# Two transformer layers on one core: small products by column quarters, three transfers issued by ScalarE, new orders in the second attention

## The chip, the core and the metric

The kernel runs on one core of a Trainium2 chip. Its engines work beside each other and meet by semaphores: TensorE (PE in the profile, its weight loads PEld), VectorE (DVE), ScalarE (ACT), GpSimd (POOL) and SyncE (SP), which issues transfers. The metric is the device time of one execution in microseconds (us), the median of several.

## What is computed

There are 32 sequences of 256 tokens with 256 channels, and one condition vector of 256 channels for each sequence. All is in fp32.

```python
# layer 0
ss1, ss2 = cond @ film1_w + film1_b, cond @ film2_w + film2_b     # scale, shift
h = rmsnorm(x) * (1 + scale1) + shift1
x = x + softmax(Q(h) K(h)^T / 16) V(h) @ proj_w + proj_b          # one head of 256
h = rmsnorm(x) * (1 + scale2) + shift2
x = x + gelu(h @ w1 + b1) @ w2 + b2                               # 256 -> 1024 -> 256
# layer 1
shift_a, scale_a, gate_a, shift_m, scale_m, gate_m = split(silu(cond) @ w_ada + b_ada)
k, q, v = split((layernorm(x) * (1 + scale_a) + shift_a) @ w_qkv)  # 16 heads of 16
x = x + gate_a * (softmax(q k^T / 16) v @ w_proj + b_proj)
x = x + gate_m * (gelu((layernorm(x) * (1 + scale_m) + shift_m) @ w1 + b1) @ w2 + b2)
```

## The kernel before

**Phases.** The residual of all sequences stays on the chip. Four phases follow each other: A (attention of layer 0, to about 255 us), B (its MLP, to about 617), C (attention of layer 1, to about 1232) and D (its MLP). In each phase every engine has a stream of its own. It is written as a loop over the sequences in which an iteration does one step of several sequences at once.

**Tables and orders.** What an engine does in an iteration stands in a table: `T_PE`, `T_ACT`, `T_DVE`, `T_POOL` and `T_SP` give each task a number t. `schedule` (L226) turns it into a skew, int(t/16), and a place, t mod 16: the task is done for the sequence that many iterations back, and an iteration's tasks are done in the order of their places. `run_pipeline` (L82) spells out the iterations 0 to 9 (`PEEL`), then runs a hardware loop of two iterations a pass, then spells out five more to empty the pipeline. An engine's order is fixed; a task that has to wait holds all tasks behind it. Tasks that are done once stand in `LATE_*` (phase A, spread over its first iterations) and `NEXT_*` (the first steps of the next phase, placed into the end of this one; 512 and up, that is iteration 32 and later).

**Main products.** A weight or an activation in fp32 is split into a high and a low part, and `mm3` (L210, the matmul on L216) makes a product from three. That is why hi_ and lo_ steps on ScalarE and VectorE precede each product.

**A sequence in C.** Statistics (stats on VectorE, L354 to L366; root and xhat on POOL, L372 to L392) and a turn: VectorE's turn (L279) writes blocks, "turn out" (L285) sends them to DRAM, "turn back" (L290) brings them back with channels on partitions. hi_h (ScalarE, L311) and lo_h (VectorE, L319) split the result for the products k, q and v (L216). hi_k, hi_q (L1644, L1648) and lo_k, lo_q (L1655, L1659) split their results, and SP's k and q (L1690) place them for the heads, z (L1683) having cleared a row. For each of eight pairs of heads, S (L1750) makes scores for the row maximum, max (VectorE, L1762); ms, mt (L1968 to L1977) and SP's md (L2102) put the maxima into the operands of ST (L1788), the scores with keys on partitions, on which exp (ScalarE, L1896) works. AV (L1806, four a sequence, tiles of 32 columns) multiplies by the values, which vout (L1922) has laid out. Y0 and Y1 (ScalarE, L1902, L1907), Y1a and Y1b (TensorE, L1816), nY1a and nY1b (VectorE, L1987, L1994: the division), Y2 (TensorE, L1824), hi_y (ScalarE, L1913, L1914) and lo_y (POOL, L2053) lead to the projection PR (L216); out0 and out1 (VectorE, L2004) apply the gate, and res and xb (POOL, L2073, L2066) add to the residual. "gates" (L2107) loads the gate of a sequence.

**What sets the order around it.** There is one bank for S and one for ST. So S of a pair waits for the maximum of the pair before (`e_max`), and ST of a pair waits for the exponential of the pair before (`e_exp`). TensorE's order in an iteration of C is, with the sequences' skews left out: S0 Y1a k ST2 S1 AV0 ST3 S2 Y1b v Y2 ST4 S3 q ST5 S4 AV1 ST6 S5 PR ST7 S6 AV2 ST0 S7 AV3 ST1. ScalarE's is Y0 exp7 exp0 exp1 Y1 exp2 exp3 hi_k vout exp4 hi_y hi_q exp5 hi_h exp6. VectorE's is stats nY1b max2 lo_k max3 ms0 mt0 max4 lo_q0 lo_q1 max5 lo_h0 out0 max6 out1 max7 lo_h1 ms1 max0 mt1 nY1a turn max1. SP's is q1, turn back, k0, md0, q0, z1, gates, k1, md1, turn out, z0. POOL's is root, xhat, lo_y, res, xb.

**Small products.** In A, between the products of the first sequences, TensorE makes the modulation of the later phases from the 32 condition vectors: film2 (4 pieces) and ada (4 pieces) by `modulation` (L486), with the weights on the side of 128 columns and the 32 vectors as what streams, then "mlp shift" (8 pieces, `shift_bias`, L198), the product of B's shift with the first MLP weight. The results have channels on partitions, 32 columns each. `gate_products` (L667) already puts the vectors on the side of the tile's columns. VectorE adds biases (`late_modulation`, `add_biases`). In B, layer 1's preparation does the same for D's shift in iteration 5 (32 matmul instructions, L198) and adds the biases in iteration 6.

Of the kernel before, what the change touches and what calls it, by code (L numbers as in the profile page):

```python
# [27 lines left out]
PEEL = 10  # L28
# [53 lines left out]
def run_pipeline(eng, n_seq, max_skew, iteration, first=0, tail=0):  # L82

    for i in range(first, PEEL):
        iteration(Seq(None, i))
    with eng.Fori(PEEL // UNROLL, (n_seq - tail) // UNROLL) as j:
# [12 lines left out]
def build(nc, a, out, mod_dram):  # L99
# [7 lines left out]
    assert TH == 2 and KT == 2 and HT == 8 and NB % UNROLL == 0  # L107
# [25 lines left out]
    with semaphores, root:  # L133
# [67 lines left out]

        def x_at(seq):
            return xv[:, seq.pair, seq.par]
# [28 lines left out]
        def run_tasks(eng, order, tasks, before=lambda name, b: None, once=(), first=0, taken=()):  # L232
# [9 lines left out]
            run_pipeline(eng, NB, MAX_SKEW, it, first)  # L242
# [208 lines left out]
        def phase_l0_attention(mlp, start):  # L451
            with ExitStack() as st:
# [39 lines left out]
                def add_bias(eng, bank, slot, dst, b, lo, norm_w):  # L492

                    for t in range(KT):
                        src, o = bank[:, (slot + t) * NB:(slot + t + 1) * NB], dst[:, t * NB:(t + 1) * NB]
# [155 lines left out]
                def film2_products(eng, n):  # L651
# [4 lines left out]
                ADA_COLS = (0, 1, 2, 3, 6, 7, 8, 9)  # L656

                def ada_products(eng, n):
# [16 lines left out]
                def mlp_shift(eng, n):  # L675
                    eng.wait_ge(s_gate, 3)
                    mlp.shift_products(eng, pmod, 0, shift0m, (n,))

                GAPS = (2.5, 8, 12, 15)
                LATE_PE = {f"film2 {n}": 16 * 3 + GAPS[n] for n in range(4)} | {  # L680
                    f"ada {n}": 16 * 4 + GAPS[n] for n in range(4)} | {"gates 0": 16 * 5 + 8, "gates 1": 16 * 5 + 12} | {
                    f"mlp shift {n}": 16 * (6 + (n + 1) // 4) + GAPS[(n + 1) % 4] for n in range(HT)}
                LATE_DVE = {"modulation": 16 * 5 + 1, "gate sums": 16 * 5 + 15, "mlp bias": 16 * 9 + 2,
                            "w1 lo0": 16 * 8 + 13.5, "w1 lo1": 16 * 9 + 13.5}
                LATE_ACT = {f"w1 hi{n}": 16 * (6 + n) + 12 for n in range(3)} | {
# [12 lines left out]
                def late_modulation(eng):  # L698
# [4 lines left out]
                    eng.wait_ge(s_mod, 4)  # L703
                    for slot, (dst, b, lo, norm_w) in enumerate((
                            (scale0m, b_film2, 0, n2), (shift0m, b_film2, 2, None),
                            (shift1a, b_ada, 0, None), (scale1a, b_ada, 2, None),
                            (shift1m, b_ada, 6, None), (scale1m, b_ada, 8, None))):
                        ins = add_bias(eng, pmod, 2 * slot, dst, b, lo, norm_w)
# [22 lines left out]
                w_m, w_vp = sb("w_m", [P, KT * D]), sb("w_vp", [P, KT * D])  # L731
                cond, orow = sb("cond", [NB, D]), sb("orow", [NB, D])
# [17 lines left out]
                def tensor(eng):  # L750
# [44 lines left out]
                    def attend(b):  # L795
# [12 lines left out]
                    late = {f"film2 {n}": lambda b, n=n: film2_products(eng, n) for n in range(4)} | {  # L808
                        f"ada {n}": lambda b, n=n: ada_products(eng, n) for n in range(4)} | {
                        f"gates {g}": lambda b, g=g: gate_products(eng, g) for g in range(2)} | {  # L810
# [1408 lines left out]
```

## Time and profile before

| | us |
|---|---|
| median of three runs | 1572.08 |
| lowest, highest | 1571.24, 1575.51 |
| span of the profiled execution | 1576.2 |
| TensorE busy in it | 1528.6 |
| VectorE busy | 1307.5 |
| ScalarE busy | 869.0 |
| GpSimd busy | 388.4 |

The profile is of one execution. A timeline lists instructions with start and duration, and in brackets the idle time of the engine ahead of it and what ended that idle time. The windows view gives the busy time of each engine in a stretch. The chain of waits goes back from the last instruction, at each step to what released it. Matmuls overlap, and their ends are modelled, so what a product costs is read from its start to the start of the next.

### The profile page before, as it was taken

What the parts mean: (1) busy time and instruction counts of PE and PEld (TensorE: products, weight loads), DVE (VectorE), ACT (ScalarE), POOL (GpSimd) and SP (SyncE); (2) the same over time, 40 slices, a digit from 0 to 9 for tenths busy, and PEclk for the clock granted to TensorE, in tenths of its full rate; (3) what the DMA queues carried; (4) which work ended last, traced back from release to release, by engine and by line L of the source; (5) the groups of instructions that cost most, each with busy time, mean ns of one, the idle gap of its engine ahead of it and who ended that gap; (6) DMA issues with size and microseconds to landing.
All of it is one profiled execution on the core that took longest, in us unless ns stands there. A gap on an engine that the chain in (4) does not pass through costs nothing.

```text
span 1576.2 us, 42177 instructions
## 1 busy us (share of the span) xinstructions
PE 1528.6 (97%) x14186; PEld 1373.0 (87%) x14186; DVE 1307.5 (83%) x2950; ACT 869.0 (55%) x1781; POOL 388.4 (25%) x525
## 2 busy tenths in 40 slices
PE   8999999999999998899999999999998999999999
PEld 7999998999999998677777777777775999999999
DVE  4788888777777787799999999999985888888886
ACT  3566664444444453566677766677665344444443
POOL 2343332010000013234344344443323200000000
PEclk9999999999999999899999999999998999999999
DMA  5700001211111111444344444443431233222332
GB/s 156 240 20 20 20 20 56 82 44 47 47 51 42 53 48 56 138 134 140 125 137 143 130 137 129 134 144 128 137 121 53 84 101 97 94 97 93 100 100 68
DMA packets 167665, 148.56 MB, mean 94 GB/s; under 512 B 24529, under 2 KB 146449, under 8 KB 167585
## 3 DMA queue, kind: packets, MB, share of 16 engines
q1 hardware_dynamic: 167424, 147.47, 29.3%
q8 instruction: 48, 0.79, 0.2%
q0 software_dynamic: 160, 0.04, 0.1%
q14 instruction: 33, 0.26, 0.1%
HBM read 62.61 MB, written 32.41 MB: 60 GB/s over the span
## 4 chain that ended last, share of the span: by engine, by line
PE 76%; issue 6%; DVE 5%; SPq 4%; DMA 4%; ACT 4%; DVEq 0%; ACTq 0%; POOL 0%; POOLq 0%
PE bank L216 58%; PE bank L1788 5%; PE bank L1806 4%; PE bank L1750 3%; ACT C_probs L1896 2%; DMA m_h_lo<-turned 2%; SPq L2102 2%; SPq L1690 2%; PE bank L1816 1%; PE bank L413 1%; PE bank L791 1%; DMA turned<-N_blocks 1%; PE bank L486 1%; PE bank L198 1%; DMA N_back<-turned 1%
## 5 line engine op out<-in xcount | busy, mean ns | idle before, releaser
L1896 ACT ACTIVATE C_probs<-bank 128x1024 f32<-128x1024 f32 x256 | 263.0, 1027 | 151.5 <-PE bank L1788 151.2
L1762 DVE TENSOR_REDUCE C_negmax<-bank 128x4 f32<-128x1024 f32 x248 | 303.6, 1224 | 30.4 <-PE bank L1750 24.1
L1127 ACT ACTIVATE D_g<-bank,D_bias 128x256 f32<-128x256 f32 x256 | 107.4, 472 | 198.2 <-PE bank L216 198.2
L1127 ACT ACTIVATE B_g<-bank,B_bias 128x256 f32<-128x256 f32 x256 | 107.4, 471 | 196.9 <-PE bank L216 196.8
L372 POOL TENSOR_TENSOR m_small<-m_small,consts 128x2 f32<-128x2 f32 x64 | 48.0, 750 | 592.0 <-DVE m_small L366 308.0
L1788 PEld LDWEIGHTS bank<-C_qs,C_kx 64*128 64x128 f32 x1024 | 77.9, 186 | 94.2 <-ACT C_probs L1896 61.2
L1788 PE MATMUL bank<-C_qs,C_kx 64*128 64x256 f32 x1024 | 130.3, 332 | 19.9 <-ACT C_probs L1896 19.8
L216 PE MATMUL bank<-B_wt_w_hi,B_g_lo 128*128 128x256 f32 x512 | 143.2, 280 | 3.7 <-DVE B_g_lo L1137 3.4
L216 PE MATMUL bank<-D_wt_w_hi,D_g_lo 128*128 128x256 f32 x512 | 141.8, 277 | 1.5 <-DVE D_g_lo L1137 1.5
L216 PE MATMUL bank<-m_h_hi,D_wt_w_lo 128*128 128x256 f32 x512 | 142.2, 278 | 0.8 <-DVE m_h_lo L432 0.8
L216 PE MATMUL bank<-m_h_hi,D_wt_w_hi 128*128 128x256 f32 x512 | 142.0, 277 | 0.0
L216 PE MATMUL bank<-m_h_lo,D_wt_w_hi 128*128 128x256 f32 x512 | 141.9, 277 | 0.0
L216 PE MATMUL bank<-m_h_hi,B_wt_w_lo 128*128 128x256 f32 x512 | 141.7, 277 | 0.0
L216 PE MATMUL bank<-B_wt_w_lo,B_g_hi 128*128 128x256 f32 x512 | 141.6, 276 | 0.0
L216 PE MATMUL bank<-B_wt_w_hi,B_g_hi 128*128 128x256 f32 x512 | 141.5, 276 | 0.0
L216 PE MATMUL bank<-D_wt_w_lo,D_g_hi 128*128 128x256 f32 x512 | 141.4, 276 | 0.0
L216 PE MATMUL bank<-D_wt_w_hi,D_g_hi 128*128 128x256 f32 x512 | 141.4, 276 | 0.0
L216 PE MATMUL bank<-m_h_lo,B_wt_w_hi 128*128 128x256 f32 x512 | 141.4, 276 | 0.0
L216 PE MATMUL bank<-m_h_hi,B_wt_w_hi 128*128 128x256 f32 x512 | 141.4, 276 | 0.0
L1806 PE MATMUL bank<-C_probs,C_vaug 128*32 128x256 f32 x2048 | 139.2, 390 | 0.0
L1750 PE MATMUL bank<-C_kx,C_qs 64*128 64x256 f32 x1024 | 115.9, 304 | 4.3 <-DVE m_xhat L1762 2.4
L1135 DVE CAST B_g_hi<-B_g 128x512 fp32r<-128x512 f32 x128 | 56.4, 440 | 65.6 <-ACT B_g L1127 65.1
(268 smaller groups left out, 4820.3 us busy)
## 6 DMA issues: line engine op xcount, KB each, us to landing
C_qs<-C_q_hi SPq DMA_DIRECT2D x128, 128.0 KB
C_kx<-C_k_hi SPq DMA_DIRECT2D x128, 128.0 KB, 2.6
C_qs<-C_q_lo SPq DMA_DIRECT2D x64, 128.0 KB
C_kx<-C_k_lo SPq DMA_DIRECT2D x64, 128.0 KB, 2.7
C_gbc<-mod_rows SPq DMA_DIRECT2D x32, 256.0 KB, 3.4
D_gbc<-mod_rows SPq DMA_DIRECT2D x32, 256.0 KB, 3.3
turned<-N_blocks SPq DMA_DIRECT2D x31, 256.0 KB, 2.0
N_back<-turned SPq DMA_DIRECT2D x124, 64.0 KB, 2.0
```

Of the source, the lines that this page charges most:

```text
L198: ins = eng.matmul(psum[:, col:col + NB], w.raw[:, k * w.N + c0:k * w.N + c0 + P], shift[:, k * NB:(k + 1) * NB], start=k == 0, stop=k == ...
L216: last = eng.matmul(out_ap, l, r, start=start and i == 0 and k == 0, stop=stop and i == n - 1 and k == 2, skip_group_check=skip)
L372: self.e_rstd.by(eng.tensor_tensor(self.rstd[:, :], self.var[:, :], neghalf[:, :], ALU.pow))
L1127: ins = eng.activation(o, p, func, bias=per_seq(bias1, 2 * u + d, b))
L1135: e_ghi.by(eng.tensor_copy(g_hi[u][:, :], g[u][:, :]))
L1690: eng.dma_start(half(stacked, b, w, slot), qk[f"{name}_{part}"][:, w * S:(w + 1) * S].bitcast(F32))\
L1750: ins = eng.matmul(spair[:, (e * TH + qh) * S:(e * TH + qh + 1) * S], qs[b.par][rows, t * S + qh:(t + 1) * S:TH], kx[b.par][rows, t * S:(t ...
L1762: e_max.by(eng.tensor_reduce(m4[:, :, :, j], spair[:, :].rearrange("p (e q k) -> p e q k", e=2, q=TH), AX, ALU.max, negate=True))
L1788: ins = eng.matmul(stpair[:, (e * TH + kh) * S:(e * TH + kh + 1) * S], kx[b.par][rows, t * S + kh * P:t * S + (kh + 1) * P], qs[b.par][row ...
L1806: ins = eng.matmul(ybank[32 * j:32 * j + 32, (g % 2) * S:(g % 2 + 1) * S], vaug[b.par][:, v0:v0 + 32], probs[h // 2 % NP][:, p0:p0 + S], s ...
L1896: e_exp.by(eng.activation(probs[t % NP][:, :], stpair[:, :], ACT.Exp, scale=scl))
L2102: eng.dma_start(half(qs, b, w, ROW_MAX)[:, :, quad * n:(quad + 1) * n], mT[w][p0:p0 + 16, :].bitcast(F32)).then_inc(s_md[w][b.par], 16)
```

## The change

**Small products.** A new helper `by_batch` puts the condition vectors (128 x 32) on the side of the tile's columns, in four groups of 32 columns; each group takes its own quarter of the weight's columns, and the result has sequences on partitions. film2, ada and mlp shift are one burst of eight matmuls each (16 instructions). ScalarE copies the result to `batch_rows` ("mod copy", "mlp copy"), and TensorE turns it back to channels on partitions ("mod T", three transposes; "mlp T", two). In A the bursts stand in iterations 3, 4 and 7, modulation on VectorE moves from place 1 to place 8 of iteration 5, the gates from iteration 5 to 6. In B the copy and the transposes stand in iteration 6 and `add_biases` in 7.

**The loop of C** begins after eight spelled-out iterations in place of ten (`C_PEEL`).

**ScalarE issues** turn out, turn back and the gates in C; SP keeps z, k, q and md.

**All orders of C are new.** TensorE's: ST7 Y1a AV2 S7 ST0 AV3 S0 ST1 k S1 ST2 Y1b AV0 S2 ST3 v Y2 ST4 S3 q S4 ST5 AV1 S5 ST6 PR S6. ScalarE's: exp0 Y1, turn out, exp1 hi_k exp2, gates, turn back, exp3 vout hi_y exp4 hi_q exp5 hi_h exp6 Y0 exp7. VectorE's: max6 turn max7 lo_h1 ms1 max0 mt1 nY1a max1 stats nY1b max2 lo_k max3 ms0 mt0 max4 lo_q0 lo_q1 max5 lo_h0 out0 out1. POOL's: lo_y root xhat xb res. SP's: md1 z0 k0 md0 q0 z1 k1 q1. Of the once-only tasks at C's end, D's root2 goes from ahead of the 31st sequence's lo_y to behind it, up1 to up3 are spread between the last pairs, lo1 goes an iteration later, and the third turn and D's gates move back on SP.

```diff
-PEEL = 10
+PEEL, C_PEEL = 10, 8
...
+        def by_batch(eng, bank, col, n, w, width, chunks, act):
+            for k in range(KT):
+                for j, lo in enumerate(chunks):
+                    ins = eng.matmul(bank[j * NB:(j + 1) * NB, col:col + n], act[:, k * NB:(k + 1) * NB],
+                                     w[:, k * width + lo:k * width + lo + n], start=k == 0, stop=k == KT - 1,
+                                     skip_group_check=True)
+            return ins
+        def by_channel(eng, bank, src, n):
+            for c in range(0, n, P):
+                ins = eng.transpose(bank[:, c:c + P], src[:, c:c + P], ident[:, :])
+            return ins
...
-                    modulation(eng, w_film2, 2 * D, (n,), condT, pmod, n)
+                    by_batch(eng, pmod, 0, P, w_film2, 2 * D, [j * P for j in range(4)], condT)
...
-                    modulation(eng, w_ada, 6 * D, ADA_COLS[2 * n:2 * n + 2], actT, pmod, 4 + 2 * n).then_inc(s_mod, 1)
+                    by_batch(eng, pmod, P, D, w_ada, 6 * D, ADA_CHUNKS, actT).then_inc(s_mod, 1)
+                def copy_modulation(eng):
+                    eng.wait_ge(s_mod, 1)
+                    eng.activation(batch_rows[:, :], pmod[:, 0:P + D], ACT.Copy).then_inc(s_mod, 1)
+                def turn_modulation(eng):
+                    eng.wait_ge(s_mod, 2)
+                    by_channel(eng, pmod, batch_rows, P + D).then_inc(s_mod, 1)
...
+                LATE_PE = {"film2": 16 * 3 + 8, "ada": 16 * 4 + 8, "mod T": 16 * 5 + 2.5, "gates 0": 16 * 6 + 2.5,
+                           "gates 1": 16 * 6 + 8, "mlp shift": 16 * 7 + 2.5, "mlp T": 16 * 7 + 15}
+                LATE_DVE = {"modulation": 16 * 5 + 8, "gate sums": 16 * 6 + 15, "mlp bias": 16 * 9 + 2,
...
+                by_batch(eng, psum, 0, 2 * P, w.raw, w.N, [2 * j * P for j in range(4)], shift).then_inc(w.s_read, 1)
...
+                T_ACT = {"turn out": 21.123, "turn back": 24.784, "hi_h": 29.096, "hi_k": 39.392, "hi_q": 43.562,
+                         "vout": 58.564, "exp0": 67.459, "exp1": 70.934, "exp2": 71.622, "exp3": 73.485,
+                         "exp4": 74.749, "exp5": 75.88, "exp6": 77.482, "Y0": 79.452, "exp7": 79.959, "Y1": 84.914,
+                         "gates": 88.446, "hi_y": 90.734}
...
-                NEXT_POOL = {"D root": 533, "D root1": 548, "D root2": 564, "D w2 lo0": 567, "D w2 lo1": 567.5, "D w2 lo2": 568,
+                NEXT_POOL = {"D root": 522.009, "D root1": 534.813, "D w2 lo0": 569.154, "D root2": 573.814,
...
+                             "turn out": lambda b: turn.send(eng, b),
+                             "turn back": lambda b: turn.fetch(eng, b),
+                             "gates": lambda b: load_gates(eng, b),
```

## Rows read from the trace of the kernel before

**Rows 1.** Windows: stretch, us, busy us per engine, clock, DMA share, GB/s.

```profile
88.00:235.00 147.00, 146.44 (x1256) 145.15 (x1257) 130.92 (x361) 100.01 (x269) 49.88 (x70) 1.00 0.07 20
350.00:550.00 200.00, 200.00 (x1766) 199.96 (x1765) 154.54 (x369) 84.76 (x201) 15.06 (x20) 1.00 0.15 49
770.00:1130.00 360.00, 353.57 (x3765) 267.01 (x3762) 333.21 (x661) 255.19 (x421) 145.07 (x200) 1.00 0.42 135
1191.10:1233.80 42.70, 34.33 (x291) 26.26 (x290) 23.47 (x44) 21.84 (x39) 16.39 (x17) 0.84 0.12 38
```

**Rows 2.** TensorE's timeline, C: start us, us, operation [idle before <-releaser].

```profile
848.87 0.51 PE L1788 MATMUL bank<-C_qs,C_kx 64*128 64x256 f32 x4 [0.36 <-ACT C_probs L1896]
...
851.12 0.51 PE L1788 MATMUL bank<-C_qs,C_kx 64*128 64x256 f32 x4
...
851.79 1.07 PE L1806 MATMUL bank<-C_probs,C_vaug 128*32 128x256 f32 x16
852.86 0.50 PE L1788 MATMUL bank<-C_qs,C_kx 64*128 64x256 f32 x4
...
853.66 1.07 PE L1806 MATMUL bank<-C_probs,C_vaug 128*32 128x256 f32 x16
...
862.49 0.51 PE L1788 MATMUL bank<-C_qs,C_kx 64*128 64x256 f32 x4
...
863.24 0.39 PE L216 MATMUL bank<-a_h_hi,C_wt_q_lo 128*128 128x256 f32 x1
```

**Rows 3.** TensorE's timeline: the projection's first product, sequences 0 and 27.

```profile
668.10 0.39 PE L216 MATMUL bank<-C_wt_proj_hi,C_y_lo 128*128 128x256 f32 x1
...
1155.23 0.39 PE L216 MATMUL bank<-C_wt_proj_hi,C_y_lo 128*128 128x256 f32 x1
```

**Rows 4.** Timeline of ScalarE ahead of the ST at 848.87.

```profile
847.05 0.85 ACT L1648 ACTIVATE C_q_hi<-bank,C_bias_q 128x256 fp32r<-128x256 f32 x2
847.76 1.05 ACT L1896 ACTIVATE C_probs<-bank 128x1024 f32<-128x1024 f32 x1
```

**Rows 5.** Timeline of TensorE, the start of phase C.

```profile
635.53 0.80 PE L1788 MATMUL bank<-C_qs,C_kx 64*128 64x256 f32 x4 [6.03 <-ACT C_probs L1896]
```

**Rows 6.** Chain of waits in A and B: start us, us, what.

```profile
40.39 0.36 PE bank L486 x4
...
44.07 0.81 PE bank L486 x8
...
45.35 0.43 PE bank L413 x4
...
309.91 3.49 PE bank L198 x32
```

**Rows 7.** Timeline of TensorE in A, around one burst of 32-column tiles.

```profile
55.63 0.39 PE L216 MATMUL bank<-a_h_hi,A_q_lo 128*128 128x256 f32 x1 [0.69 <-DVE A_q_lo L858]
...
57.23 1.05 PE L667 MATMUL bank<-A_w_ada,A_actT 128*32 128x256 f32 x4
58.21 0.39 PE L216 MATMUL bank<-A_v_hi,A_pT_lo 128*128 128x256 f32 x1
58.43 0.28 PE L216 MATMUL bank<-A_v_lo,A_pT_hi 128*128 128x256 f32 x1
```

**Rows 8.** Timeline of SP's queue: the three orders moved.

```profile
852.56 0.34 SPq L2107 DMA_DIRECT2D C_gbc<-mod_rows  x1
...
859.57 0.37 SPq L285 DMA_DIRECT2D turned<-C_blocks  x1
...
863.07 0.50 SPq L290 DMA_DIRECT2D m_h_lo<-turned  x1
```

**Rows 9.** Timelines of POOL and TensorE, the end of phase C.

```profile
1213.35 0.70 POOL L372 TENSOR_TENSOR m_small<-m_small,consts 128x2 f32<-128x2 f32 x1 [15.38 <-DVE m_small L366]
...
1215.42 0.55 PE L216 MATMUL bank<-C_wt_proj_hi,C_y_lo 128*128 128x256 f32 x1 [2.48 <-POOL C_y_lo L2053]
```

More of the change, by code:

```diff
@@ L79, in wait, with run_pipeline @@
             eng.wait_ge(self.sem, seq.num * self.per + self.base + k)
-def run_pipeline(eng, n_seq, max_skew, iteration, first=0, tail=0):
-    for i in range(first, PEEL):
+def run_pipeline(eng, n_seq, max_skew, iteration, first=0, tail=0, peel=PEEL):
+    for i in range(first, peel):
         iteration(Seq(None, i))
-    with eng.Fori(PEEL // UNROLL, (n_seq - tail) // UNROLL) as j:
+    with eng.Fori(peel // UNROLL, (n_seq - tail) // UNROLL) as j:
         for u in range(UNROLL):
@@ L230, in schedule, with run_tasks @@
             return [(int(t // SLOTS), n) for t, n in sorted(tasks, key=lambda task: task[0] % SLOTS)]
-        def run_tasks(eng, order, tasks, before=lambda name, b: None, once=(), first=0, taken=()):
+        def run_tasks(eng, order, tasks, before=lambda name, b: None, once=(), first=0, taken=(), peel=PEEL):
             def it(i):
@@ L673, in gate_sums, with mlp_shift @@
                     eng.tensor_tensor(gates, pmod[0:NB, :], b_gate[:, :], ALU.add).then_inc(s_gate, 1)
-                def mlp_shift(eng, n):
+                def mlp_shift(eng):
                     eng.wait_ge(s_gate, 3)
[L677 to L683, printed above, removed]
+                    mlp.shift_products(eng, pmod, shift0m)
+                LATE_PE = {"film2": 16 * 3 + 8, "ada": 16 * 4 + 8, "mod T": 16 * 5 + 2.5, "gates 0": 16 * 6 + 2.5,
+                           "gates 1": 16 * 6 + 8, "mlp shift": 16 * 7 + 2.5, "mlp T": 16 * 7 + 15}
+                LATE_DVE = {"modulation": 16 * 5 + 8, "gate sums": 16 * 6 + 15, "mlp bias": 16 * 9 + 2,
                             "w1 lo0": 16 * 8 + 13.5, "w1 lo1": 16 * 9 + 13.5}
-                LATE_ACT = {f"w1 hi{n}": 16 * (6 + n) + 12 for n in range(3)} | {
+                LATE_ACT = {"mod copy": 16 * 4 + 13.5, "mlp copy": 16 * 7 + 7} | {f"w1 hi{n}": 16 * (6 + n) + 12 for n in range(3)} | {
                     "w2 hi0": 16 * 6 + 5.5, "w2 hi1": 16 * 6 + 15, "w2 hi2": 16 * 7 + 5.5, "w2 hi3": 16 * 7 + 15,
@@ L1565, in phase_l1_attention @@
                 PAIRS = range(NT)
-                T_PE = {"k": 31.427, "q": 39.777, "S0": 47.014, "S1": 49.045, "S2": 50.555, "v": 51.681,
[4 rows of a table removed]
-                T_ACT = {"hi_h": 31.465, "hi_k": 39.929, "hi_q": 42.206, "vout": 56.131, "exp0": 67.08, "exp1": 67.093,
-                         "exp2": 68.512, "exp3": 71.344, "exp4": 72.226, "exp5": 79.134, "exp6": 79.775, "Y0": 81.441,
-                         "exp7": 82.356, "Y1": 83.803, "hi_y": 88.581}
-                T_DVE = {"stats": 0.622, "turn": 14, "lo_h0": 24.331, "lo_h1": 25.442, "lo_k": 34.476,
[4 rows of a table removed]
@@ L1885, in tensor @@
                     v_tok(FIRST)
[L1886 removed]
+                    run_tasks(eng, schedule(0, T_PE, NEXT_PE), tasks, before, once=NEXT_PE, taken=TAKEN, peel=C_PEEL)
                 def scalar(eng):
```

122 lines of the change are left out of this document (68 added, 54 removed), and 16 rows, old and new, of tables (T_DVE, T_PE).

## The prediction

> **What bounds the kernel now.** I read the windows first, since each phase has its own limit. In phases A (past its start) and B TensorE has no gap: 146.44 us busy of 147 and 200.00 of 200 [rows 1]. There a matmul taken off TensorE is worth its full time, and work on any other engine is free until it makes TensorE wait. In phase C it is 353.57 of 360, VectorE 333.21, ScalarE 255.19. That stretch holds 20 sequences, so TensorE shows 17.68 us a sequence, VectorE 16.66 and ScalarE 12.76. TensorE's figure is too high as a floor, because a matmul that waits for a part of its input is drawn longer. So I read next one sequence in TensorE's own order. A pair ST+S costs 0.67 us from its start to the next product where nothing is late (851.12 to 851.79), and 0.80 (852.86 to 853.66) to 0.75 (862.49 to 863.24) where S stands behind a row maximum of VectorE [rows 2]. Four of the eight pairs are long in this way, by 0.13, 0.19, 0.19 and 0.08 us, 0.59 together; the first and the last are shown. Once a sequence ST stands idle for 0.36 us until an exponential is ready [rows 2]. The steady step, from 668.10 to 1155.23 us in 27 sequences, is 487.13/27 = 18.04 us [rows 3]. So 18.0 - 0.36 - 0.59 = 17.05 us is TensorE's own work, and the rest, near 0.95, is a matter of order. The late exponential is explained by ScalarE's queue: hi_q (two instructions, 0.85 us from 847.05) stands directly ahead of the exponential that begins at 847.76, and the ST that waits goes off when that one has ended [rows 2, 4].
> Last come the two ends of C. After its first scores TensorE waits 6.03 us for the first exponential [rows 5]. In the last 42.70 us it is busy for only 34.33, at a granted clock of 0.84, so part of them at the lower of its two levels (1.2 instead of 2.4 GHz) [rows 1].
>
> **Small products (A, B).** Removed from A's path: four film2 pieces of 0.36, four ada pieces of 0.81 [rows 6], and eight shift pieces, which I put at film2's 0.36 since they have its form: 1.44 + 3.24 + 2.88 = 7.56 us. Added: three bursts of 16 instructions on 32-column tiles. The nearest row is AV, 16 instructions of that tile in 1.07 us (851.79 to 852.86) [rows 2]; ada and shift are as wide, film2 half as wide, 0.7 as a middle between half and all of it: 2.8. Five transposes at 0.43/4 = 0.11 [rows 6]: 0.55. Each change of tile shape costs about 0.1 us: behind the one burst of such tiles that A has now, the second full-tile matmul comes 0.22 after the first, and twelve of them take 57.23 - 55.63 = 1.60, or 0.13 each [rows 7]; 0.1 a switch and 0.2 a burst, of which AV's 1.07 may hold a part already, 0.3 in all. That is 3.65, a gain of 3.9. The two copies are off TensorE's path if ScalarE does them before the transposes come up, several places later in the order; the six modulation sums on VectorE now stand in the middle of an iteration, with lo_h and lo_q queued behind them, and could stop TensorE for about 1 us, as lo_q does for 0.69 now [rows 7]. Range 2.5 to 4.9.
> In that stretch the Trainium skill speaks against this edit: "TensorEngine Tiling (Array Packing)", Key Properties, says that a change of tiling mode drains TensorE. The rows agree, with 0.1 us on either side; the page has no price. By it alone the bursts could cost more than the 0.3 that I add, which is the third rival below.
> B's 32 instructions of 3.49 us [rows 6] become 16 and two transposes, 1.07 + 0.22: a gain of 2.2; 3.0 at most if copies and neighbours overlap, 0 if the copy on ScalarE makes TensorE wait for it.
>
> **The order of C's loop.** Nothing is taken out here; ST, S, AV, Y, projections and every DMA remain. I laid the new tables out with the row durations, engine by engine. On ScalarE hi_q now stands between exp4 and exp5 alone, hi_y ahead of exp4, Y0 beside exp6: every exponential has ended when its ST comes, so the 0.36 goes. On VectorE two things change: turn goes from ahead of max1 to between max6 and max7, and both outs stand together ahead of max6. There S7 is late by 0.26 (the outs wait for PR and push max6), S0 by 0.11, S5 by 0.06: 0.43 in place of 0.59. That makes 17.05 + 0.43 = 17.5 us. Both ends: 17.2, if the outs do not push max6, and 17.9, if only the exponential is repaired and half of that comes back behind VectorE. Over the 27 steps: 487.1 - 472.5 = 14.6 us gained, between 3.8 and 22.7.
> **ScalarE's three orders.** SP gives up 0.34 (gates), 0.37 (turn out) and 0.50 (turn back) a sequence [rows 8]; what an order costs on ScalarE no row shows. From below nothing; from above SP's 1.21 us. I take 1.21, which ScalarE can carry: 12.76 + 1.21 = 14.0 of 17.5 us. The waits are what counts. Turn out waits for VectorE's turn, with exp1 and all that follows queued behind it; turn is VectorE's second item, after max6, and ScalarE has exp0 and Y1 to do first, so I find it done. Turn back waits for the landing: exp1, hi_k (two, like hi_q), exp2 and the gates stand between, 1.05 + 0.85 + 1.05 + 0.34 = 3.3 us [rows 4, 8], against 3.50 between the two issues on SP now [rows 8], so exp3 may be late by 0.2 and is not on the path then. Gates wait for a residual two sequences older. On SP the orders k, q, z and md come earlier for it; nothing in the steady step waited for them, so I count 0.
>
> **Loop from eight.** Two iterations that were spelled out become one pass of the loop. A step outside it and one inside it are the same order on every engine; cost 0.
>
> **The start of C.** hi_h of the third sequence still stands ahead of the first exponential, so the 6.03 us wait [rows 5] stays; k and q of the second sequence get out some 4.5 us earlier, since SP is no longer held by turn back, but the second sequence's S0 waits for max7, now queued behind lo_h0 and turn. I take a loss of 0.5; from 2 gained to 3 lost, half of that wait.
>
> **The end of C.** Before, POOL did D's root2 ahead of lo_y of the 31st sequence, stood idle 15.38 us until VectorE had D's statistics, and so held the projection for 2.48 us on TensorE [rows 9]. Now root2 comes after lo_y, and D's up products are spread between the pairs of the last sequence, so that exponentials do not wait for them. D's lo1 also leaves its place ahead of ready work on VectorE. What is left by rows is the stretch's 34.33 us busy [rows 1]. At a clock of 0.84 part of these are long, so the work at full clock is some 34.33 x 0.84 = 29 us. An estimate between them, 33.7, gives 9 us gained; 13 if all of the excess goes, 0 if a new wait (the split steps of D behind gelu) takes the old one's place. The two steps ahead of it are costed like those of the loop, 2 x 0.5 = 1.0, from 2 gained to 3 lost, since D's first steps lie in them.
>
> **Sum.** 3.9 + 2.2 + 14.6 - 0.5 + 1.0 + 9 = 30.2 us. The profiled execution took 1576.2, so it becomes 1546.0; it lay 4.1 above the median of 1572.08, so the median becomes 1542.
>
> **Rivals.** First, *VectorE takes the gain*. With 16.66 us of work [rows 1] against 17.5 it has 0.8 of slack a step; if stats and outs land badly against S, the step stays at 17.85 (27 x 0.19 = 5.1 gained) and the tail gives 4: 3.9 + 2.2 - 0.5 + 5.1 + 1.0 + 4 = 15.7, so 1556. For it: four of eight S already wait for VectorE. Against: no maximum is later in the new order but max6 and max7.
> Second, *everything fits*: step 17.2 and tail at 29.7: 3.9 + 2.2 - 0.5 + 22.7 + 1.0 + 13 = 42.3, so 1530.
> Third, *tile changes and copies eat the small products*: both gains are gone, 24.1 is left, so 1548. The one burst in A now shows 0.1 a switch, which speaks against it.
> Fourth, the slower one: *ScalarE's DMA orders stand in the chain of exponentials*. ST to exp to ST is a chain with two steps in flight; if an order holds ScalarE for 0.6 us or more and turn out finds VectorE's turn 0.3 late, with exp1 to exp3 behind them, up to 3 x 0.6 + 0.3 = 2.1 us a sequence go onto the path, less the 0.5 that the order saves: step 19.6, a loss of 27 x 1.6 = 43 less 15 from the other parts, near 1600 at its worst; at 1.4 of it (step 18.9) a loss of 23 less 15, 1580. It decides from a step of 18.6 on, where the loop's loss is as large as the other gains. For it: no row shows such an order, and one wait of ScalarE already reaches TensorE today. Against: 3.5 us of ScalarE's time a step are free even with the 1.21. The Trainium skill's "DMA: Bandwidth & Descriptors", Issuing engines are not separate DMA queues, says that another issuing engine only saves the issuer's own time; by it the move gains nothing by itself, and I count nothing for it.
>
> **How the numbers follow.** Forecast 0.50 (1542, own range 1534 to 1552), VectorE 0.17, all fits 0.12, tile changes 0.07, ScalarE's orders 0.08, and 0.06 for several shortfalls that leave nothing. A measurement of this kernel tells about 0.3%, 4.7 us, from no change. Faster is 0.50 + 0.17 + 0.12 + 0.07 = 0.86, same 0.06, slower 0.08. The range takes in the first two rivals and their bounds: 1529 to 1563.
>
> **What would show it.** A step between projections of 17.5 us in the loop, no idle of ST behind the exponential, the S of pairs 7 and 0 a little long; A and B shorter by 3.9 and 2.2 up to a fixed point in each; POOL's lo_y of the 31st sequence not behind a 15-us wait, and PR without 2.48 us idle. I am wrong if ScalarE shows waits ahead of exp1 or exp3 (orders), if VectorE's idle is gone while the step stays near 17.9, or if D's first products wait for statistics that were done before.

## The result, and the profile after

The changed kernel takes 1565.35 us (median of 4 runs, 1563.92 to 1565.55), the kernel before beside it 1572.96. The ratio is 0.9941, with a 95% interval of 0.9925 to 0.9956: 7 to 12 us faster (the two medians differ by 7.6), where 30 were forecast; the time lies above the range's end of 1563. The profiled execution spans 1563.7 us against 1576.2, 12.5 less. These 12.5 us can be laid out along TensorE's fixed points, that is, products that both kernels have:

| stretch | forecast | measured in the two profiles |
|---|---|---|
| to the third sequence's transposes in A | 0 | -3.40 |
| small products of A (to the eleventh sequence's transposes) | -3.9 | -3.90 |
| rest of A | 0 | -0.24 |
| start of B (first 96 matmuls) | 0 | +1.55 |
| small products of B | -2.2 | -2.23 |
| start of C (to the first projection) | +0.5 | +0.92 |
| 27 steps of C | -14.6 | +5.22 |
| end of C (to the last projection) | -10.0 | -10.51 |
| D | 0 | about 0 |

Two rows of this are not what was forecast. The kernel before reached the third sequence's transposes at 36.57 us, the changed one at 33.17; in other runs a kernel with the old small products got there at 35.06, and those with the new between 31.97 and 36.38. Only one film2 piece of 0.37 us is among the old work ahead of that point, so most of the 3.40 is the spread of the first loads. And the start of B ran at a lower clock, below. The end of C varies too: with the old tables the kernel of the first experiment took 75.16 us from the 28th projection to the last, the kernel before 77.17, the changed one 66.66; against the former the gain is 8.5, not 10.5.

Windows of the changed kernel; they answer to [rows 1]:

```profile
88.00:235.00 147.00, 147.00 (x1265) 145.89 (x1266) 129.67 (x357) 99.30 (x267) 45.86 (x66) 1.00 0.07 20
254.70:262.20 7.50, 7.42 (x51) 7.43 (x52) 5.12 (x18) 0.91 (x3) 0.70 (x1) 0.77 0.27 76
350.00:550.00 200.00, 199.26 (x1755) 198.96 (x1754) 153.22 (x365) 84.91 (x202) 13.07 (x18) 1.00 0.15 49
770.00:1130.00 360.00, 348.24 (x3719) 259.46 (x3717) 336.10 (x654) 256.85 (x415) 143.71 (x196) 1.00 0.42 134
1190.90:1221.20 30.30, 29.20 (x291) 23.02 (x290) 17.78 (x40) 21.48 (x37) 14.02 (x15) 1.00 0.15 46
```

A and B have next to no gaps, as before. In C TensorE is busy for 348.24 of 360 us in place of 353.57, and VectorE a little longer, 336.10 instead of 333.21. The end of C, 30.30 us from the 30th projection to the last one's end, took 42.70 before, and the granted clock there is 1.00 in place of 0.84. At the start of B the granted clock is 0.77, a mean of the two levels (2.4 and 1.2 GHz); it was 1.00 before. In the 10.20 us ahead of it TensorE had been busy for 8.25 us in the changed kernel, and for 8.32 in the stretch before that answers to it (252.00 to 262.20). Over 250 to 270 us the clock was 0.91 in eight of the fifteen profiles with the new small products and 1.00 in seven, with early and late starts among both, and 1.00 in the two profiles with the old; why it fell is not settled, nor whether the new small products have a part in these 1.55 us.

The first projection product of sequences 0 and 27, which answers to [rows 3]:

```profile
660.81 0.39 PE L230 MATMUL bank<-C_wt_proj_hi,C_y_lo 128*128 128x256 f32 x1
...
1153.16 0.39 PE L230 MATMUL bank<-C_wt_proj_hi,C_y_lo 128*128 128x256 f32 x1
```

492.35 us in 27 steps, 18.24 each, against 18.04. In the part that is the same in both (from the tenth to the 26th projection) the step is 18.21 us now and 17.99 before. It is here that the forecast failed.

One step of the changed kernel on TensorE, which answers to [rows 2]:

```profile
845.18 0.66 PE L1860 MATMUL bank<-ident,C_ysb 128*128 128x128 f32 x4
845.77 1.07 PE L1850 MATMUL bank<-C_probs,C_vaug 128*32 128x256 f32 x16
...
847.45 1.07 PE L1850 MATMUL bank<-C_probs,C_vaug 128*32 128x256 f32 x16
848.63 0.51 PE L1794 MATMUL bank<-C_kx,C_qs 64*128 64x256 f32 x4
...
855.35 0.60 PE L1868 MATMUL bank<-ident,C_ytok 128*128 128x128 f32 x4
855.96 0.50 PE L1832 MATMUL bank<-C_qs,C_kx 64*128 64x256 f32 x4
...
858.92 1.07 PE L1850 MATMUL bank<-C_probs,C_vaug 128*32 128x256 f32 x16
860.53 0.51 PE L1794 MATMUL bank<-C_kx,C_qs 64*128 64x256 f32 x4 [0.54 <-DVE C_negmax L1806]
```

ST no longer waits behind ScalarE: the 0.36 us is gone. Three other things are longer. A Y1 (L1860) takes 0.59 us to the next start, AV, where it took 0.41 ahead of a product; TensorE in the kernel before:

```profile
855.52 0.66 PE L1816 MATMUL bank<-ident,C_ysb 128*128 128x128 f32 x4
855.93 0.37 PE L216 MATMUL bank<-a_h_hi,C_wt_k_lo 128*128 128x256 f32 x1
```

AV takes 1.18 and 1.61 ahead of S0 and S5 in place of 1.00, since S waits for a maximum. And ST4 (855.96) comes 0.61 after Y2, in other steps up to 1.00, where 0.53 is enough; what it waits for is seen in the waits of TensorE from 770 to 1130 us (line waited for: us in total, times, longest):

```profile
PE bank L1794 <- DVE C_negmax L1806: 6.1, 17, 0.6
PE bank L1832 <- DMA C_qs<-C_mT: 2.5, 10, 0.4
```

Averaged over the steps from the 12th to the 24th projection, start to start, in us a step (my sums from the timelines):

| | before | after |
|---|---|---|
| four products of 12 matmuls | 6.25 | 6.27 |
| eight pairs of S and ST | 5.92 | 5.41 |
| Y1, twice | 0.83 | 1.18 |
| Y2 up to the ST behind it | 0.53 | 0.78 |
| AV, four times | 4.46 | 4.57 |
| step | 17.99 | 18.21 |

The pairs lost their waits, 0.51 us, and AV the 0.36 behind ScalarE; but S behind VectorE now puts 0.57 on AV, Y1 takes 0.35 more and ST4 0.25. Without these three the new order adds up to 6.27 + 5.41 + 0.83 + 0.53 + 4.00 = 17.04 us, the forecast's own work of TensorE. The three are not independent, as the experiment with the transfers on SP shows.

### The profile page after: what moved, and what is told of

The parts are those of the page before. It is cut to its first block, busy times and chain, and to the rows that moved or that the text cites. A ratio compares the mean times of both kernels' runs of the same rounds, so it can differ in the third digit from the quotient of the medians.

```text
span 1563.7 us, 42240 instructions
## 1 busy us (share of the span) xinstructions
PE 1510.9 (97%) x14145; PEld 1352.5 (86%) x14145; DVE 1314.0 (84%) x2950; ACT 878.9 (56%) x1784; POOL 392.3 (25%) x525
## 4 chain that ended last, share of the span: by engine, by line
PE 73%; DVE 12%; DMA 5%; issue 5%; SPq 2%; ACT 1%; DVEq 1%; ACTq 0%
PE bank L230 59%; DVE C_negmax L1806 6%; PE bank L1794 5%; DMA C_qs<-C_mT 4%; PE bank L1850 3%; PE bank L1832 3%; SPq L2147 2%; PE bank L1860 2%; DVE C_msplit L2015 1%; PE bank L427 1%; PE bank L812 1%; DVE C_msplit L2017 1%; PE bank L592 0%; DVE C_mT L2024 0%; PE bank L500 0%
## 5 line engine op out<-in xcount | busy, mean ns | idle before, releaser
L1806 DVE TENSOR_REDUCE C_negmax<-bank 128x4 f32<-128x1024 f32 x248 | 303.0, 1222 | 31.4 <-PE bank L1794 29.5
L1794 PEld LDWEIGHTS bank<-C_kx,C_qs 64*128 64x128 f32 x1024 | 81.0, 194 | 98.2 <-DVE C_negmax L1806 69.1
L1794 PE MATMUL bank<-C_kx,C_qs 64*128 64x256 f32 x1024 | 128.4, 329 | 29.6 <-DVE C_negmax L1806 16.0
L2100 POOL TENSOR_TENSOR C_y_lo<-C_y_f,C_y_hi 128x512 fp32r<-128x512 f32 x32 | 41.2, 1288 | 316.1 <-ACT C_y_hi L1957 176.3
L1832 PE MATMUL bank<-C_qs,C_kx 64*128 64x256 f32 x1024 | 106.2, 285 | 5.2 <-DMA C_qs<-C_mT 3.9
```

The costliest lines, as they stand in the source:

```text
L1794: ins = eng.matmul(spair[:, (e * TH + qh) * S:(e * TH + qh + 1) * S], qs[b.par][rows, t * S + qh:(t + 1) * S:TH], kx[b.par][rows, t * S:(t ...
L1806: e_max.by(eng.tensor_reduce(m4[:, :, :, j], spair[:, :].rearrange("p (e q k) -> p e q k", e=2, q=TH), AX, ALU.max, negate=True))
L1832: ins = eng.matmul(stpair[:, (e * TH + kh) * S:(e * TH + kh + 1) * S], kx[b.par][rows, t * S + kh * P:t * S + (kh + 1) * P], qs[b.par][row ...
L2100: e_ylo.by(eng.tensor_tensor(y_lo[:, :], y_f[:, :], y_hi[:, :].bitcast(F32), ALU.subtract))
```

## Experiments

Two theories stood at the outset. Theory one: VectorE, and what delays it, sets the step of C's loop. Theory two: ScalarE's three orders stand in the chain of exponentials.

**Small products alone.** C's tables, its loop start and SP's transfers are those of before.

```diff
-PEEL, C_PEEL = 10, 8
+PEEL, C_PEEL = 10, 10
-                T_PE = {"k": 36.661, "q": 41.452, ...
+                T_PE = {"k": 31.427, "q": 39.777, ...
```

> The changed small products of A and B alone; phase C with the orders, the loop start and SP's transfers of before. By the trace of the changed kernel the small products give 3.9 us in A and 2.2 us in B, 6.1 together: against the kernel before 6 us less, 1566 to 1568. If tile changes or copies ate that gain (my third rival), it is within 1 us of before. Whatever stands between this and the changed kernel is C's.

Measured: 1566.87 us, ratio 0.995 (0.9936 to 0.9964), so 6 to 10 us below before. From the third to the eleventh sequence's transposes it takes 60.79 us, like the changed kernel, against 64.69. So the small products are nearly all of the change's gain, and all that was done in C comes to 1.4 us by the two ratios, no more than the measurement can tell from nothing.

**The three orders back on SP.** First at the places they have on ScalarE, with turn back behind k0 and q0:

```diff
-                T_ACT = {"turn out": 21.123, "turn back": 24.784, "hi_h": 29.096, ...
+                T_ACT = {"hi_h": 29.096, ...
-                T_SP = {"z0": 35.381, ...
+                T_SP = {"turn out": 21.123, "turn back": 24.784, "gates": 88.446, "z0": 35.381, ...
```

> The changed kernel, but turn out, turn back and the gates are issued by SP again, at the same places. Theory one (VectorE and what delays it sets the step of C's loop): the step stays at 18.2 us within 0.15, the time within 4 us of the changed kernel's 1565. Theory two (ScalarE's orders and their waits stand in the chain of exponentials): the step falls by 0.4 us or more, the time by 11 us or more.

Measured: 1838.04 us, a step of 27.3. That told nothing of ScalarE: turn back comes too late for hi_h there, and the exponentials queue behind hi_h. TensorE's waits show it:

```profile
PE bank L1832 <- ACT C_probs L1940: 91.4, 13, 7.2
```

Mended, with the three ahead of md1, z0 and k0 (turn out 16.3, turn back 17.0, gates 81.1):

> The changed kernel with turn out, turn back and the gates on SP, now ahead of md1, z0 and k0 (in the first trial turn back stood behind k0 and q0 and came too late for hi_h). Theory one (ScalarE's orders cost the loop nothing): step 18.2 within 0.15, the time within 4 us of 1565. Theory two (they cost it 0.4 us or more): the time falls by 11 us or more.

Measured: 1566.13 us, ratio 0.995 (0.9933 to 0.9967), step 18.19. Theory two falls: who issues the three makes no difference, as long as they are in time. One thing does change. TensorE's waits have a single cause now:

```profile
PE bank L1794 <- DVE C_negmax L1806: 10.9, 20, 0.6
```

ST4 comes 0.53 after Y2 in every step, so its wait for md1's transfer is gone; but AV ahead of S0 and S5 takes 0.80 us more a step than without a wait (start to start; the list leaves out waits under 0.15 us), where it was 0.57, and the step is the same. So the 0.25 at ST4 is no cost of its own: where ST4 is late, S5 behind it waits that much less for its maximum. Why it does not matter who issues them is seen in ScalarE's queue in the changed kernel:

```profile
848.68 0.39 ACT L1951 ACTIVATE C_ysb<-bank 128x256 f32<-128x256 f32 x1
848.80 0.35 ACTq L299 DMA_DIRECT2D turned<-C_blocks  x1
848.96 0.38 ACT L1951 ACTIVATE C_ysb<-bank 128x256 f32<-128x256 f32 x1
849.44 1.03 ACT L1940 ACTIVATE C_probs<-bank 128x1024 f32<-128x1024 f32 x1
...
851.70 1.02 ACT L1940 ACTIVATE C_probs<-bank 128x1024 f32<-128x1024 f32 x1
851.93 0.35 ACTq L1728 DMA_DIRECT2D C_gbc<-mod_rows  x1
852.40 0.38 ACTq L304 DMA_DIRECT2D m_h_lo<-turned  x1
```

The orders take 0.35, 0.35 and 0.38 us in the queue, 1.08 together and near the estimate of 1.21, but beside Y1's activations and under an exponential, not between them, so the step does not feel them.

**Half of the keys in the maximum**, in the changed kernel and in the one before:

```diff
-    ...rearrange("p (e q k) -> p e q k", e=2, q=TH), AX, ALU.max, negate=True))
+    ...rearrange("p (e q k) -> p e q k", e=2, q=TH)[:, :, :, 0:S // 2], AX, ALU.max, negate=True))
```

> The changed kernel, but the row maximum of each pair in C reads half of the keys (a part of the computation is left out), some 0.5 us less for each of eight reductions on VectorE; nothing else changes. Theory one (VectorE sets the step): the step falls from 18.2 to near TensorE's own 17.1, at most 17.5, the time by 19 to 30 us. Theory two (ScalarE): it falls by less than 0.3, the time by less than 8 us.

> The kernel before, but the row maximum of each pair in C reads half of the keys (a part of the computation is left out). The prediction put TensorE's own work at 17.05 us a step, the waits behind VectorE at 0.59 and behind an exponential at 0.36. If that is right for the order of before, the step falls from 18.0 to 17.4 here, 16 us less. With the same edit the changed kernel has steps of 17.6 and 18.0 in turn: if this one is at 17.4, the new order itself holds more of TensorE's time (0.59 instead of 0.41 at each Y1, now ahead of 32-column tiles).

Measured, one run each: 1548.21 us and a step of 17.79 for the changed kernel, 1556.51 us and 17.54 for the one before. The window of the changed kernel with half of the keys, for VectorE's relief:

```profile
770.00:1130.00 360.00, 356.73 (x3808) 267.93 (x3804) 268.28 (x670) 262.44 (x426) 147.46 (x200) 1.00 0.43 138
```

and that of the kernel before with half of the keys:

```profile
770.00:1130.00 360.00, 353.26 (x3872) 269.60 (x3870) 259.66 (x676) 260.45 (x430) 148.10 (x204) 1.00 0.43 138
```

VectorE has 13.3 and 12.7 us a step instead of 17.0 and 16.7. The steps fall by 0.42 and 0.44 us, so VectorE's maxima do hold TensorE in both. In the changed kernel that is less than theory one expected (a step of at most 17.5), since AV's surplus of 0.57 goes to 0.01 but Y1 stays at 0.59, ST4 goes on waiting (0.72 after Y2), and the pairs take 0.18 more. In the kernel before, 0.5 is left above TensorE's own 17.05, most of it the 0.36 behind the exponential, as the prediction had it.

**Taking POOL's work from under VectorE's.** In the changed kernel POOL's lo_y lies beside the first step of ms0. POOL's timeline:

```profile
857.41 1.28 POOL L2100 TENSOR_TENSOR C_y_lo<-C_y_f,C_y_hi 128x512 fp32r<-128x512 f32 x1 [10.20 <-ACT C_y_f L1958]
```

and VectorE's:

```profile
858.03 0.70 DVE L2015 CAST C_msplit<-C_negmax 128x16 fp32r<-128x16 f32 x1
...
859.25 1.23 DVE L1806 TENSOR_REDUCE C_negmax<-bank 128x4 f32<-128x1024 f32 x1
```

The cast takes 0.70 us and ends 0.04 after lo_y; max4 follows, and S5 waits for it. Over the loop, the groups of VectorE's lines in the kernel before (busy us, mean ns of one | idle us ahead, and what ended it):

```profile
L1762 DVE TENSOR_REDUCE C_negmax<-bank 128x4 f32<-128x1024 f32 x160 | 195.9, 1224 | 14.6 <-PE bank L1750 9.4
L319 DVE SCALAR_TENSOR_TENSOR a_h_lo<-m_h_lo,scale1a,a_h_hi 128x256 fp32r<-128x256 f32 x40 | 19.7, 491 | 0.0
...
L1659 DVE SCALAR_TENSOR_TENSOR C_q_lo<-bank,C_bias_q,C_q_hi 128x256 fp32r<-128x256 f32 x40 | 17.3, 474 | 0.0
L2004 DVE TENSOR_TENSOR C_tmp<-bank,C_gbc 128x256 f32<-128x256 f32 x40 | 16.8, 419 | 2.6
...
L1968 DVE CAST C_msplit<-C_negmax 128x16 fp32r<-128x16 f32 x40 | 6.7, 167 | 1.8
```

and in the changed kernel:

```profile
L1806 DVE TENSOR_REDUCE C_negmax<-bank 128x4 f32<-128x1024 f32 x158 | 193.2, 1223 | 15.4 <-PE bank L1794 13.9
L333 DVE SCALAR_TENSOR_TENSOR a_h_lo<-m_h_lo,scale1a,a_h_hi 128x256 fp32r<-128x256 f32 x40 | 24.6, 614 | 0.0
...
L2015 DVE CAST C_msplit<-C_negmax 128x16 fp32r<-128x16 f32 x39 | 13.3, 340 | 0.7
```

The cast went from 167 to 340 ns and lo_h from 491 to 614, twice each: 0.35 and 0.25 us a sequence more on VectorE. The Trainium skill's "SBUF — State Buffer", SBUF: two separate sides, says that VectorE and GpSimd share a pair of ports under an exclusive lock that is held for a whole instruction; the cast that ends with lo_y agrees.

Four kernels tried to undo it. With xb ahead of lo_y and ScalarE's hi_y ahead of vout (`"xb": 89.0`, `"hi_y": 90.5`):

> The changed kernel with two moves that take POOL's work away from under VectorE's steps on data in SBUF: POOL's xb goes ahead of lo_y (it lay beside lo_h0, 0.82 instead of 0.49 us), and ScalarE's hi_y ahead of vout, so that lo_y is over earlier (it lay beside the first step of ms0, 0.70 instead of 0.17 us). If VectorE sets the step and POOL delays it, VectorE's work falls by 0.5 to 0.75 us a sequence and the step by 0.3 to 0.7: the time by 8 to 19 us. If the longer steps of VectorE are hidden, no change within 3 us.

Measured: 1586.64 us, 21 slower than the changed kernel, step 18.90. lo_h fell to 0.48 us, but vout now stands behind hi_y, and q needs vout's bank:

```profile
PE bank L230 <- ACT C_vaug L1966: 15.1, 19, 1.0
```

With lo_y in two halves (a loop over two instructions of 256 columns):

> The changed kernel, but POOL's lo_y in C is two instructions of half the width. In the changed kernel the first step of ms0 on VectorE ends with lo_y (0.70 us instead of 0.17), max4 follows it, and S5 on TensorE stands idle 0.3 to 0.6 us behind max4. If POOL's instruction holds up VectorE's step, ms0's first step falls to 0.25 or less, S5's idle time goes, the step falls by 0.25 to 0.45 and the time by 7 to 12 us against the changed kernel's 1565. If the lengthening has another cause, or S5 finds the next wait at the same place, within 3 us of 1565.

Measured: 1567.19 us, step 18.32. The cast stayed at 0.34 on average, and the step of ms0 behind it went from 0.18 to 0.22 us: the second half holds up what the first let through. The expectation failed. With that and xb ahead of lo_y, hi_y left where it was:

> As the one before, and POOL's xb ahead of lo_y, where VectorE works on PSUM alone, in place of beside lo_h0 (0.82 us instead of 0.49). ScalarE's order stays as in the changed kernel (in the kernel with hi_y ahead of vout the q product waited 1.0 us for vout). If POOL's steps under VectorE's are what holds max4 and max7 back, S5's and S0's waits both go and the step falls to 17.4 to 17.6, which is what the starts of TensorE's groups add up to in the new order: the time by 16 to 22 us, 1543 to 1549. If TensorE's own sum is at fault alone, no change within 4 us.

Measured: 1566.66 us, step 18.34. lo_h fell to 0.48, and the outs behind it then waited for PR for as long (0.31 in the step looked at); xb, which waits for its gates until 857.1, pushed lo_y to 858.5. Nothing gained. Last, lo_y of 16 columns in the loop:

```diff
-                        e_ylo.by(eng.tensor_tensor(y_lo[:, :], y_f[:, :], ...
+                        n = KT * S if b.reg is None else 16
+                        e_ylo.by(eng.tensor_tensor(y_lo[:, 0:n], y_f[:, 0:n], ...
```

> The changed kernel, but in the hardware loop POOL's lo_y writes 16 of its 512 columns (a part of the computation is left out), so that nothing of POOL lies beside ms0; the halves let the next of VectorE's steps be held up in place of the first. If POOL beside ms0 delays max4 and S5, ms0's first step is 0.17 in all, S5's idle time falls from 0.3 to 0.6 to at most 0.25 and the loop's step by 0.25 to 0.4: 6 to 9 us in 23 steps. If not, within 3 us.

Measured, one run: 1564.99 us, step 18.08. AV ahead of S5 is at 1.19 in the step shown, on TensorE:

```profile
859.46 1.07 PE L1850 MATMUL bank<-C_probs,C_vaug 128*32 128x256 f32 x16
860.65 0.51 PE L1794 MATMUL bank<-C_kx,C_qs 64*128 64x256 f32 x4
```

and the cast on VectorE at 0.17:

```profile
858.57 0.17 DVE L2015 CAST C_msplit<-C_negmax 128x16 fp32r<-128x16 f32 x1
```

The step falls by 0.13 where 0.25 or more was expected. So POOL beside ms0 costs a part, 0.1 us of the step on average: a real cost, not the cause.

**Y1a ahead of full tiles**, on top of halves and xb (`"Y1a": 84.58`):

> As the one before, and Y1a on TensorE stands ahead of k (full tiles) and not ahead of AV2 (32-column tiles). In the changed kernel a Y1 takes 0.59 us to the next start ahead of AV, in the kernel before 0.41 ahead of a product of full tiles. If the change of tile shape next to Y1 is what costs it, Y1a falls from 0.59 to 0.41, and the step by 0.1 to 0.2 where TensorE is the bound: 3 to 5 us. If not, no change within 1.5 us, or a loss where the division on VectorE comes late.

Measured: 1572.55 us, step 18.49, 6 slower than without it. TensorE, Y1a and the product behind it:

```profile
852.55 0.66 PE L1860 MATMUL bank<-ident,C_ysb 128*128 128x128 f32 x4
852.96 0.36 PE L230 MATMUL bank<-a_h_hi,C_wt_k_lo 128*128 128x256 f32 x1
```

0.41 us: what stands next to Y1 sets its price, as expected. But AV2 and S7 come earlier by that, and wait for max6 instead (AV up to S7 1.56 us, 1.00 without a wait). The piece got cheaper and the step longer. ST4 does not wait here either (0.53 after Y2).

**The order of before with single repairs.** First with the once-only tasks of the new end:

> The small products of the change, C's loop with the orders of before (step 18.0 us, transfers on SP, loop from ten), and the once-only tasks at C's end as in the change. By the traces the parts of the change are worth: small products 6 us less, the new loop 5 us more, the new end 10 us less. If the end's gain comes from the once-only tasks, this kernel is 15 us below before, about 1559, and 6 us below the changed kernel. If it comes from the new loop orders too, it stands near the small products alone, 1567.

Measured: 1576.46 us, ratio 1.0019 (1.0005 to 1.0032): some 10 us slower than the small products alone. The new end's tasks do harm among the old orders: 3.7 us up to the last projection and 6.0 in D. So they do not bring the gain at the end by themselves; the new orders with the old tasks were not run, so whether it takes both is open. Then with hi_q behind exp5 as well (`"hi_q": 47.3`):

> As the one before, and hi_q stands behind exp5 on ScalarE instead of ahead of it; lo_q on VectorE waits for max4 anyhow until that time. The 0.36 us that ST idles behind exp5 each step should go. If that is free, the step falls from 18.0 to 17.65, which is what the starts of VectorE's instructions add up to, and the time by 9 us against the one before, to about 1550. If VectorE's start-to-start sum binds already, the wait moves to S and the step stays within 0.1.

Measured: 1577.28 us, step 17.95 instead of 18.00. The 0.36 us behind exp5 is gone, AV is at 1.00 everywhere, and eight pairs of S and ST take 6.34 us instead of 5.92: the wait has moved to S, nearly whole. But the expectation gave a wrong reason. It took lo_q to have room until then; in the trace lo_q on VectorE, which waited for nothing before (L1659, above), now waits for hi_q, 8.4 us in 20 steps:

```profile
L1697 DVE SCALAR_TENSOR_TENSOR C_q_lo<-bank,C_bias_q,C_q_hi 128x256 fp32r<-128x256 f32 x41 | 18.0, 479 | 8.4 <-ACT C_q_hi L1686 8.4
```

These 0.42 us delay the maxima behind lo_q, and so S. So the place of hi_q on ScalarE costs the order of before about 0.4 us on either side of exp5, and the run does not tell whether VectorE's own sum binds.

**lo_h off VectorE, with nothing left out.** ScalarE writes the scaled h to a free buffer and POOL subtracts, first in the order of before with hi_q behind exp5, then in the changed kernel (VectorE's turn then waits for POOL's step of the sequence before):

```diff
+                def whole_h(eng, b):
+                    for t in range(KT):
+                        ins = eng.activation(turn.by_block(turn.blocks, t), turn.tokens(t), ACT.Copy,
+                                             scale=per_seq(norm.scale, t, b))
+                    norm.e_hi.by(ins)
+                def low_h(eng, b):
+                    norm.e_hi.wait(eng, b)
+                    lo, hi = norm.lo[b.par], norm.hi[b.par]
+                    ins = eng.tensor_tensor(lo[:, :], turn.blocks, hi[:, :].bitcast(F32), ALU.subtract)
+                    norm.e_lo.by(ins)
```

> Nothing is left out here. The changed small products, with C's orders, loop start and SP transfers of before, hi_q behind exp5 (the kernel of that order had steps of 17.95 with no idle time on ScalarE's account), and lo_h taken off VectorE: ScalarE writes the scaled h to the turn's free buffer in two steps behind exp6, POOL subtracts the high part in one. VectorE has about 1.0 us less a sequence. If VectorE's start-to-start sum (near 17.9) is what binds the order of before, the step falls to 17.3 to 17.6 and the time by 9 to 17 us against the small products alone (1567). If TensorE's order or the waits on ScalarE bind, it stays within 0.15 of 17.95.

> The changed kernel with lo_h taken off VectorE in the same way (ScalarE's two steps behind hi_h, POOL's behind xhat). If VectorE binds here too, S5's and S0's waits go, but TensorE's own work is 0.3 larger in this order (0.59 at a Y1 instead of 0.41) and ST4 may wait for a maximum's transfer: step 17.6 to 17.9 in place of 18.2, the time by 8 to 16 us against 1565. If the new order's loss lies elsewhere (ScalarE, the transfers), within 4 us of 1565.

Measured: 1574.67 us, step 18.20 and 1572.59 us, step 18.38; ratios 0.9992 (0.9980 to 1.0005) and 0.9983 (0.9972 to 0.9994); both slower than without the move (the small products alone, and the changed kernel). VectorE has less to do, but ScalarE's extra microsecond delays Y0 and Y1, for which AV then waits (first kernel, TensorE's waits):

```profile
PE bank L1869 <- ACT C_ysb L1970: 7.6, 20, 0.4
```

In the second the outs wait longer for PR, and S5 and ST4 wait as before. In the first VectorE sits idle behind S and hi_q for 33 us in 20 steps, so there it does not set the step. These two don't tell VectorE's share: they show that work taken off one engine in an order laid out for all five comes back as a wait on another.

**The loop from ten** (`C_PEEL = 10`):

> The changed kernel with C's loop begun after ten spelled-out iterations, as before. The prediction put the loop's earlier start at no cost: within 2 us of 1565. If a pass of the loop costs more than two spelled-out iterations, this one is faster by more than that.

Measured: 1564.81 us, ratio 0.9935 (0.9909 to 0.9961), step 18.21. The loop's start costs and gives nothing, as forecast.

Of the kernels that do the whole work none was faster than the changed one by more than its measurement can tell.

## Why the prediction was wrong

**Small products: right.** 3.90 and 2.23 us against 3.9 and 2.2, though one of the four film2 pieces, 0.37 us, stands ahead of the point from which the 3.90 is counted; the bursts and the turned-back products as they stand in the chain of waits of the changed kernel (film2, ada, a turn; B's burst):

```profile
35.19 0.57 PE bank L206 x16
...
42.43 1.00 PE bank L206 x16
...
47.85 0.33 PE bank L213 x3
...
303.93 1.00 PE bank L206 x16
```

0.57 and 1.00 us for bursts of 16, where 0.7 and 1.07 were counted.

**Start and end of C: right in size.** 0.92 lost against 0.5; 10.5 gained against 10.0 (8.5 against the small products alone). At the start S0 of the second sequence does wait for max7 longer (7.85 us of idle time in place of [rows 5]). At the end lo_y of the 31st sequence is no longer behind D's root, and PR has no idle time ahead of it; POOL there:

```profile
1203.38 1.29 POOL L2100 TENSOR_TENSOR C_y_lo<-C_y_f,C_y_hi 128x512 fp32r<-128x512 f32 x1 [8.46 <-ACT C_y_hi L1957]
1204.64 1.28 POOL L190 TENSOR_TENSOR D_wt_w_lo<-D_raw_w,D_wt_w_hi 128x512 fp32r<-128x512 f32 x1
1205.88 0.70 POOL L386 TENSOR_TENSOR m_small<-m_small,consts 128x2 f32<-128x2 f32 x1
```

The reason was only half right: the experiment with the old loop shows that the new tasks don't bring this by themselves, so that the size came out is in part luck.

**Loop from eight and ScalarE's orders: right**, at nothing.

**The step of C's loop: wrong, by 0.7 us a step and 20 us over the 27 steps.** The step that failed is "17.05 + 0.43 = 17.5". Both terms were taken from the old order or a hand layout, and both are too small for the new order.
- *17.05, TensorE's own work*, is not fixed by its content. In the new order both Y1 stand ahead of AV, and cost 0.59 instead of 0.41: 0.35 us a step, which makes 17.4. The rule of the Trainium skill that the prediction weighed in A ("TensorEngine Tiling (Array Packing)", Key Properties: a change of tiling mode drains TensorE) agrees with this; the prediction did not ask about it here. With the maxima halved, the steps in which ST4 does not wait are still 17.55 to 17.63 us, so the higher price then stands in the step. In the full kernel that is not shown: one Y1 at 0.41 did not shorten it.
- *0.43, S behind VectorE*, is 0.80. The kernel with the transfers back on SP shows it alone: TensorE waits for nothing but maxima, 0.80 us a step, and 17.4 + 0.80 is its whole step, 18.19. In the changed kernel nearly the same time shows as 0.57 at S and 0.25 at ST4, which waits for md1's transfer; that wait was forecast at 0 because nothing waited for SP in the old order, but it goes without the step getting shorter. The places are others too: S0 0.18 and S5 0.52 to 0.71 in the kernel with the transfers on SP, where the layout had S7 0.26, S0 0.11 and S5 0.06. POOL's lo_y beside ms0, which the layout had at 0.17, is about 0.1 of it; why the rest of S5's maximum is late was not traced.

Behind the second term lies that VectorE was taken as having 0.8 us of slack. TensorE was read start to start, and VectorE by busy time, 16.66 us a step [rows 1]. But VectorE also stands between two of its own instructions that depend on each other. In the kernel before it sat idle behind TensorE for 9.4 us ahead of the maxima and at most 2.6 ahead of the outs in 20 steps (L1762 and L2004, above), 0.60 a step, which leaves 17.39. That is not a floor, since short waits are in it: with the same work and hi_q behind exp5 it waited for 9.5 us (maxima) and 8.4 (lo_q) in 20 steps, which leaves 17.05. So a step of 17.5 left VectorE 0.1 to 0.45 us, and in the changed kernel the two engines wait for each other: VectorE 0.70 us a step for S (13.9 us in 19.8 steps, L1806 above), TensorE about 0.8 for the maxima.

That the maxima hold TensorE is shown by halving them: S's waits go from 0.57 to 0.01, and the step falls by 0.4 in either order. The first rival, *VectorE takes the gain*, is nearest to what happened. Its step of 17.85 is 17.05 + 0.80, the very wait that was measured, and only Y1's 0.35 is missing; but it named stats and outs, not ms0 and max4, so the agreement is luck. With the transfers in time, every order tried has steps between 17.95 and 18.9 us. How low an order could go with the work as it is stays open, and so does VectorE's exact share; moving work off VectorE with nothing left out did not shorten the step.

## What to carry to other kernels

Sum every engine start to start, not by busy time, before saying that an order leaves it slack: gaps between dependent instructions belong to it. A price read in one order holds only for the same neighbours; when a task moves, look at what then stands before and behind it, on its engine and on the one that shares its ports. Where two engines answer each other within a step, a wait removed on a third may simply change its name, so undo that one wait alone in the old order first, and look in that trace at what the move itself now delays. Waits add up only if taking one away shortens the step.

## What the runs showed of the hardware

- A cast of 128 x 16 on VectorE took 0.17 us alone and 0.70 beside a GpSimd subtraction, ending 0.04 after it; halving the GpSimd instruction did not free it, the second half held it up again.
- The same four transposes cost 0.41 us up to the next start ahead of 128-column products and 0.59 ahead of 32-column ones.
- A DMA order on ScalarE stood 0.35 us in its queue while an activation ran.
- The first loads put the third sequence's transposes anywhere between 32.0 and 36.6 us in the profiles of this case; between the two profiles compared here that is 3.4 us, a quarter of their difference.
- With the same small products and much the same work ahead, the clock over 250 to 270 us was 0.91 in eight profiles and 1.00 in seven.
